# Last stage of a fused attention block: one batch's steps placed among the last score units, last tile's relus block by block

## The diff under test

PE turns the fifth part's units (part 4) ahead of the last weighing of tile 1 instead of behind it, and the third batch's `turn_middle` follows them, ahead of that weighing; the first half of that batch's `up` stands right behind the sixth part's units. ACT takes the turned middle between the exponentials of part 4 and of part 5. For the tile that comes last (tile 0), each of the four 128x128 up products has a bank of its own and signals by itself; ACT relus blocks 0 and 2, DVE blocks 1 and 3, and the down products wait block by block. Nothing is computed more or less often.

```diff
         DOWN_BANK = ["psP", "psP", "psP"]
         TILE_ATTEND_BANK = {1: "psS0", 0: "psS3"}
         TILE_MIDDLE_BANK = {1: "psS0", 0: "psQ"}
-        TILE_UP_BANK = {1: ("psB0", "psB1"), 0: ("psS2", "psS0")}
+        TILE_UP_BANK = {1: ("psB0", "psB0", "psB1", "psB1"), 0: ("psS2", "psS0", "psB0", "psB1")}
         TILE_DOWN_BANK = {1: "psS1", 0: "psS3"}
 
         def q_source(b):
...
-            def tile_hidden(k, t):
-                act.wait_ge(s_tup, 2 * k + 1)
+            def first_hidden(t):
+                act.wait_ge(s_tup, 1)
                 for i in range(2):
                     ins = nc.scalar.activation(h_last[:, i, t * TILE:(t + 1) * TILE],
-                                               bank[TILE_UP_BANK[t][0]][:, i * TILE:(i + 1) * TILE], ACT.Relu,
+                                               bank[TILE_UP_BANK[t][i]][:, i * TILE:(i + 1) * TILE], ACT.Relu,
                                                bias=col(C_B1 + i))
                 ins.then_inc(s_th, 1)
+
+            def second_hidden(t, i):
+                act.wait_ge(s_tup, 3 + i)
+                nc.scalar.activation(h_last[:, i, t * TILE:(t + 1) * TILE], bank[TILE_UP_BANK[t][i]][:, 0:TILE], ACT.Relu,
+                                     bias=col(C_B1 + i)).then_inc(s_th, 1)
 
 
             act.wait_ge(s_fill, 1)
...
             part_exponentiate(m - 1, 0)
             part_less_max(m, 2)
             part_exponentiate(m - 1, 1)
+            take_middle(LATE)
             part_exponentiate(m, 0)
             part_exponentiate(m, 1)
-            take_middle(LATE)
             hidden(LATE, 0)
             hidden(LATE, 1)
-            for k, t in enumerate(QUERY_ORDER):
-                tile_middle(k, t)
-                tile_hidden(k, t)
+            tile_middle(0, QUERY_ORDER[0])
+            first_hidden(QUERY_ORDER[0])
+            tile_middle(1, QUERY_ORDER[1])
+            second_hidden(QUERY_ORDER[1], 0)
+            second_hidden(QUERY_ORDER[1], 2)
 
         @block.vector
         def _(dve):
...
-            def tile_hidden(k, t):
-                dve.wait_ge(s_tup, 2 * k + 2)
+            def first_hidden(t):
+                dve.wait_ge(s_tup, 2)
                 for i in range(2, FT):
                     ins = nc.vector.tensor_scalar(h_last[:, i, t * TILE:(t + 1) * TILE],
-                                                  bank[TILE_UP_BANK[t][1]][:, (i - 2) * TILE:(i - 1) * TILE],
+                                                  bank[TILE_UP_BANK[t][i]][:, (i - 2) * TILE:(i - 1) * TILE],
                                                   col(C_B1 + i), 0.0, ALU.add, ALU.max)
                 ins.then_inc(s_hv, 1)
+
+            def second_hidden(t, i):
+                dve.wait_ge(s_tup, 3 + i)
+                nc.vector.tensor_scalar(h_last[:, i, t * TILE:(t + 1) * TILE], bank[TILE_UP_BANK[t][i]][:, 0:TILE],
+                                        col(C_B1 + i), 0.0, ALU.add, ALU.max).then_inc(s_hv, 1)
 
             def tile_out(k, t):
                 dve.wait_ge(s_tdown, k + 1)
...
-            tile_hidden(0, QUERY_ORDER[0])
+            first_hidden(QUERY_ORDER[0])
             gate_down(LATE)
-            tile_hidden(1, QUERY_ORDER[1])
+            second_hidden(QUERY_ORDER[1], 1)
+            second_hidden(QUERY_ORDER[1], 3)
...
-            def tile_up(k, t):
+            def first_up(t):
                 for i in range(2):
-                    ps = claim(TILE_UP_BANK[t][i], (s_hv if i else s_th, k + 1))
-                    pe.wait_ge(s_txmT, k + 1)
+                    ps = claim(TILE_UP_BANK[t][2 * i], (s_hv if i else s_th, 1))
+                    pe.wait_ge(s_txmT, 1)
                     for j in range(2):
                         ins = nc.tensor.matmul(ps[:, j * TILE:(j + 1) * TILE], weights(C_W1 + (2 * i + j) * TILE),
                                                xmT[:, t * TILE:(t + 1) * TILE], start=True, stop=True)
                     ins.then_inc(s_tup, 1)
 
+            def second_up(t):
+
+                for i in range(FT):
+                    ps = claim(TILE_UP_BANK[t][i])
+                    pe.wait_ge(s_txmT, 2)
+                    nc.tensor.matmul(ps[:, 0:TILE], weights(C_W1 + i * TILE), xmT[:, t * TILE:(t + 1) * TILE], start=True,
+                                     stop=True).then_inc(s_tup, 1)
+
             def tile_down(k, t):
                 ps = claim(TILE_DOWN_BANK[t], (s_tgy, k + 1))
                 for i in range(FT):
-                    if i == 0:
-                        pe.wait_ge(s_th, k + 1)
-                    if i == 2:
-                        pe.wait_ge(s_hv, k + 1)
+                    if k:
+                        pe.wait_ge(s_hv if i % 2 else s_th, 2 + i // 2)
+                    elif i % 2 == 0:
+                        pe.wait_ge(s_hv if i else s_th, 1)
                     ins = nc.tensor.matmul(ps[:, 0:EMB], h_last[:, i, t * TILE:(t + 1) * TILE], weights(C_W2 + i * EMB),
                                            start=(i == 0), stop=(i == FT - 1))
                 ins.then_inc(s_tdown, 1)
...
             mix_y(1)
             for m in range(1, PARTS):
                 part_scores(m)
-                if m == 5:
-                    weigh_tile(0, 1, 1)
                 turn_part(m - 1, 0)
                 turn_part(m - 1, 1)
                 if m == 1:
...
                     attend(LATE)
                 if m == 3:
                     weigh_tile(0, 1, 0)
+                if m == 5:
+                    turn_middle(LATE)
+                    weigh_tile(0, 1, 1)
 
             turn_part(PARTS - 1, 0)
             turn_part(PARTS - 1, 1)
-            turn_middle(LATE)
+            up(LATE, 0)
             tile_attend(0, 1)
             weigh_tile(1, 0, 0)
             weigh_tile(1, 0, 1)
-            up(LATE, 0)
             up(LATE, 1)
             tile_attend(1, 0)
             tile_turn(0, 1)
             down_half(LATE, 0)
-            tile_up(0, 1)
+            first_up(1)
             tile_turn(1, 0)
             down_half(LATE, 1)
-            tile_up(1, 0)
+            second_up(0)
             tile_down(0, 1)
             tile_down(1, 0)
 
```

## What the kernel has to compute

```python
xn = layernorm(x)
# s: attention block on xn
h = layernorm(xn, ln1); q, k, v = split(h @ in_proj_w.T + in_proj_b)
attn = softmax(q @ k.T / sqrt(8) + causal_relative_mask)
x1 = xn + (attn @ v) @ out_w.T + out_b
s = x1 + relu(layernorm(x1, ln2) @ w1.T + b1) @ w2.T + b2      # 128 -> 512 -> 128
# g: gate on xn
g = silu(sigmoid(xr @ W_r.T) * (relu(xk @ W_k.T) ** 2 @ W_v.T))
out = x + s * g
```

## Where the time went without the edit

| | |
|---|---|
| time, median of 3 runs | 102.21 us (99.84 to 103.8) |
| the profiled execution | 100.9 us; span of its slowest core 99.1 us (97.2 to 99.1 over the cores) |
| granted clock of that core | 0.983 (other cores 0.997 to 1.000) |
| PE busy | 90.8 us (92% of the span) |
| DVE, ACT, POOL busy | 74.9, 64.8, 67.1 us |
| chain of waits, by engine | PE 74%, DVE 10%, ACT 5%, issue 4%, DMA 3%, POOL 1% |

### Its profile

The page is one execution under the profiler, slowest core; times in us unless marked ns, Lnnn a source line. Parts: engine busy times, 40 slices in busy tenths (PEclk is TensorE's granted clock), DMA queues, the critical chain, the costliest instruction groups (busy, mean ns, idle before and its releaser), DMA issues.

```text
span 99.1 us, 2864 instructions; the slowest of 8 cores (97.2 to 99.1 us)
## 1 busy us (share of the span) xinstructions
PE 90.8 (92%) x961; PEld 68.9 (70%) x961; DVE 74.9 (76%) x385; ACT 64.8 (65%) x149; POOL 67.1 (68%) x93
## 2 busy tenths in 40 slices
PE   5967869899999999999999999999999999799970
PEld 1325448586777779777776896797788897688960
DVE  4484698899796849999999788752696999484470
ACT  5023286799976976878978784698717764846500
POOL 7568599979533759894797797759605579932820
PEclk9998599999999999999999999999999999999999
DMA  2989995000000000000000000000100100000011
GB/s 57 149 157 255 341 345 223 20 0 0 0 3 7 0 0 10 0 0 0 3 7 0 0 0 10 0 0 0 60 0 0 53 0 13 0 0 0 0 57 56
DMA packets 3215, 4.52 MB, mean 46 GB/s; under 512 B 256, under 2 KB 2432, under 8 KB 3200
## 3 DMA queue, kind: packets, MB, share of 16 engines
q1 hardware_dynamic: 3200, 4.34, 15.4%
HBM read 3.81 MB, written 0.52 MB: 44 GB/s over the span
## 4 chain that ended last, share of the span: by engine, by line
PE 74%; DVE 10%; ACT 5%; issue 4%; DMA 3%; POOL 1%; ACTq 0%; POOLq 0%; DVEq 0%
PE psB L1025 20%; PE psQ L1155 7%; PE psS L1118 6%; PE psP L1194 6%; DVE score L774 5%; PE psS L1212 5%; PE psS L1115 5%; PE psQ L1253 3%; DMA xin<-in_x 3%; PE psS L1185 2%; PE psP L1025 2%; PE psS L1285 2%; PE psQ L1185 2%; PE psP L1185 2%; PE psP L1076 2%
## 5 line engine op out<-in xcount | busy, mean ns | idle before, releaser
L774 DVE CUSTOM_DVE_ANT_0 score<-psS,relA 128x128 f32<-128x128 f32 x96 | 27.7, 352 | 6.1 <-PE psS L1118 6.1
L1025 PE MATMUL psB<-cst,score 128*128 128x128 f32 x192 | 27.6, 280 | 0.8 <-ACT prob L599 0.7
L1025 PEld LDWEIGHTS psB<-cst,score 128*128 128x128 f32 x192 | 20.7, 141 | 8.7 <-issue 5.7
L377 POOL TENSOR_TENSOR score<-negmax,score 128x256 f32<-128x256 f32 (+1 forms) x24 | 19.3, 826 | 8.9 <-DVE negmax L774 8.8
L568 ACT ACTIVATE prob<-psB 128x512 f32<-128x512 f32 x36 | 20.2, 595 | 6.8 <-PE psB L1025 6.8
L560 ACT ACTIVATE score<-score,negmax 128x128 f32<-128x128 f32 (+1 forms) x40 | 15.5, 453 | 2.2 <-DVE negmax L774 2.2
L386 POOL TENSOR_TENSOR score<-negmax,score 128x512 f32<-128x512 f32 (+1 forms) x8 | 6.5, 826 | 6.8 <-DVE negmax L847 6.8
L599 ACT ACTIVATE prob<-psB 128x512 f32<-128x512 f32 x12 | 6.6, 595 | 6.6 <-PE psB L1025 6.6
L847 DVE CUSTOM_DVE_ANT_0 score<-psS,relA 128x256 f32<-128x256 f32 (+1 forms) x32 | 9.3, 354 | 1.9 <-PE psS L1212 1.9
L354 POOL TENSOR_TENSOR kM<-kT,cst 128x768 f32<-128x768 f32 (+2 forms) x5 | 7.3, 1467 | 2.7 <-ACT kT L527 2.7
L1155 PE MATMUL psQ<-prob,vst 128*32 128x256 f32 (+1 forms) x192 | 9.0, 329 | 0.0
(11 more groups left out here) (145 smaller groups left out, 168.3 us busy)
## 6 DMA issues: line engine op xcount, KB each, us to landing
relA<-in_rel_qk SPq DMA_DIRECT2D x4, 512.0 KB, 9.7
cst<-in_consts SPq DMA_DIRECT2D x1, 704.0 KB, 9.9
xin<-in_x SPq DMA_DIRECT2D x4, 128.0 KB, 5.8
out<-yo SPq DMA_DIRECT2D x3, 128.0 KB, 1.9
cst<-in_consts SPq DMA_DIRECT2D x1, 256.0 KB, 8.8
cst<-in_consts SPq DMA_DIRECT2D x1, 200.5 KB, 3.9
out<-yo SPq DMA_DIRECT2D x2, 64.0 KB, 2.1
```

Source lines behind the costliest of these rows:

```text
L377: ins = nc.gpsimd.tensor_tensor(rows, top, rows, ALU.subtract)
L774: ins = nc.vector.tensor_tensor_reduce(out=score[:, g % 2, j, keys], in0=bank[f"psS{j}"][:, keys], in1=relA[:, n % HEADS, SEQ - (t + 1) * ...
L1025: return nc.tensor.transpose(dst, src, ident)
```

## Expected

From 80 us PE's list was taken to set the end, then DVE's chain for tile 0. Of 1.07 us in stops about 0.4 us would stay gained: 102.21 less 0.4 gives 101.8 us, range 99.8 to 103.0 us.

## Timing with the edit

Faster: a run takes 0.7% less time than it did.

The changed kernel took 0.993 of the time before (95% interval 0.991 to 0.995), about 0.7 us less: median 100.56 us of 6 runs (99.22 to 214.25) against 101.1 us of 6 (99.84 to 103.8).

What follows compares the result with a forecast made beforehand.

Steps and rivals of the forecast that it cites:

- PE's three stops: In PE's list: two waits for ACT's exponentials (0.25, 0.41 us) and late relus slowing third batch's down products (0.41 us).
- About 0.4 us of that reach the end: At tile 0's out projection: PE arrives early and waits for DVE, so of 1.07 us about 0.4 us stay.
- DVE's chain for tile 0: Next limit after PE's stops: heads ready at 89.03 us, out projection let DVE go on at 89.73 us, some 0.7 us later.
- The relus block by block bring nothing: Last sixteen down products: they run 1.80 us without a break, so no relu was waited for and nothing is gained.

## Looking back

### Why the prediction was near in size and wrong in place

The prediction was 101.8 us, 0.4 us less than the 102.21 us known then (a median of three that spread from 99.84 to 103.8 us); measured was a median of 100.56 us and 0.993 of the time before, about 0.7 us less. That the size came near is luck: the 0.4 us were to come from a stretch that gained nothing. The main cause of the gain is one that it did not name: PE's last 16 KB load of instructions no longer falls among the last stores. Behind the last down products' start the cores took 5.18 us on average before and 4.65 us after, though PE and DVE do the same work there in the same time (DVE's last result is ready 2.6 us after that start in both).

- *PE's three stops go (0.25, 0.41 and 0.41 us, 1.07 us together).* Right: none of them is left in the trace after.
- *About 0.4 us of that reach the end, as DVE's chain for tile 0 has some 0.7 us to spare.* This step failed. From the last part's first score to the first of the last down products it takes 13.58 us before and 13.61 us after: nothing is left. The 0.7 us had been read from the normalised heads being ready to DVE's next start, and held PE's own projection, which began 0.28 us after the heads. The real slack was smaller still, as the row that starts that chain shows: tile 0's weighing began 6.09 us behind the last part's first score before (84.98 less 78.89) and 6.18 us after (85.21 less 79.03), since the middle's turn and half the up products now stand ahead of it and fill what the stops gave back. The chain from there (heads, projection, layernorm on DVE and POOL) ends in tile 0's turn, at 11.62 us before and 11.64 us after. In the trace before that turn already started 0.15 us after DVE's layernorm result, as it does after (0.14 us), only that PE was busy until then, so the row showed no wait. Two chains of one length ran side by side, and the profile's chain of waits prints one.
- *The relus block by block bring nothing, as no down product waits for a relu.* Right as to the waits: DVE's last result comes 2.60 us after the first of the last down products with them and 2.61 us without. Wrong as to the time: with the relus alone, in the old order, the last stretch fell to 4.64 to 4.69 us on every core, all of the gain there, while the new order alone took 1.0166 (1.008 to 1.026) of the time before. With either edit the last load of PE's instructions starts at another point: 0.26 to 0.88 us behind the first of the last down products with the relus alone, 2.9 to 3.1 us behind it on six of eight cores with the order alone, 1.36 to 1.43 us behind it on seven of eight before.
- *What comes behind the last result stays as it is.* Never said, taken for granted, and so a term put at nothing without a reason: the time from DVE's last result to the end was 2.80 us before on a core at full clock and 2.04 us after, 0.76 of the 0.77 us that the last stretch got shorter there.

That the load is the cause is shown by kernels with the work, order and relus of before, and 22 or 34 idle instructions more on PE (waits for a semaphore that has long been set): cores on which the load came ahead of the last down products took 4.64 to 4.83 us from there, cores of the same executions on which it did not took 4.88 to 5.36 us. How it costs time is in the DMA packets: on the core looked at, one sixteenth of the 128 KB store goes through only once the load has ended. Over ten profiles, where the load starts 1.31 to 1.47 us behind the first of the last down products, the span ends 2.51 to 2.72 us behind the load's end, whether the load lasts 0.90 or 1.45 us. In time, the new order alone took 101.27 and 101.57 us in its undisturbed executions, and 99.49 us in the only one that it had with 34 idle instructions more, which moved the load out of the stores' way. That the kernel before becomes as fast as the changed one by such instructions was not shown: they cost 0.36 us ahead, and cores at a lower clock set its times. Open is why waits block by block move the load: two idle instructions at the front of the list did not, so the number alone is not it. A list that runs ahead until a wait holds it, and meets the block's end sooner when the last waits are shorter, would fit (before, the load starts 0.6 us after the last relu ends on core 0), but that was only argued.

### What to carry to other kernels

When a reorder seems to pay, cut both traces at marks inside the kernel before crediting it: here the reordered stretch gained nothing and the end, which no edit aimed at, gained all. Look at the DMA view of the last few microseconds for packets that are not yours; a change of a few waits can push an instruction load under the final stores or out of their way, and a gain won so can be lost by the next edit. And before counting a wait as a gain, look for a second chain that ends at the same place with no wait shown.

### What the runs showed of the hardware

One 16 KB instruction packet among 256 KB of stores cost 0.2 to 0.8 us at the end (4.84 to 5.41 us against 4.65 us), and under the last store 0.8 to 2.1 us (5.43 to 6.80 us). It moves as one packet in 0.9 to 2.2 us. Before, one sixteenth of a store (sixteen packets of 512 B) started only as it ended; with the order alone, on four cores, just one of the last store's 16 parts landed late, by 1.8 to 1.9 us. That the two shared one DMA engine fits this, though no row names the engine.

Idle instructions early had a side effect. With 22 of them, 29 of 72 cores had a mean granted clock of 0.985 or less, against 8 of 96 cores of the kernel before, run beside it. On core 2 of its profile the clock was at half, the lower of TensorE's two levels (1.2 of 2.4 GHz), from 9.6 to 16.4 us; busy time by stretch, columns as above:

```profile
9.60:16.40 6.80, 5.61 (x37) 3.36 (x30) 4.02 (x27) 2.60 (x7) 5.50 (x5) 0.50 0.94 310
16.40:92.00 75.60, 74.21 (x862) 58.19 (x859) 61.29 (x323) 57.46 (x132) 51.55 (x69) 1.00 0.02 7
```

Ahead of that PE had waited 0.81 us and 0.82 us for ACT where it waited 0.72 us and 0.62 us in the kernel before (core 0). Core 0 of the same execution waited as long as core 2 and kept its clock at 1.000, so these two waits alone do not decide it.
